# A fused two-layer kernel: p and k laid ahead of f_hl, x made first as the block begins, and unread products in the first turn's waits

## The diff under test

Five things are changed. (1) Where GpSimd lays out p and k for a segment, it does so after it has made the next turn's f_xl and before the four f_hl of this turn, not after them. (2) As the block begins, ScalarE makes f_xh ahead of its first r. (3) GpSimd makes f_xl between the small and the large copy of the first p. (4) The twelve starting increments of semaphores go from ScalarE to the transfer queue's engine, x_in first. (5) TensorE makes four products of weights with weights, which nothing reads, before its first gate product, and in the first turn four more before each of the four waits for an f_gl.

```diff
@@ sync @@
+        sp.sem_inc(x_in, 16)
+        sp.sem_inc(a_ok, NB)
+        ...
+        sp.sem_inc(xt_in, 16)
         sp.wait_ge(c.p_out, 32 * (B // 2) - 16)
         load(1, 1)
@@ gpsimd: lay_p, seg == 0 @@
                 pool.tensor_copy(tok_p[0][:, 1, 0:BLK, :], ...).then_inc(p_begun, 1)
+                input_rest(Slot(0))
                 rest = pool.tensor_copy(tok_p[0][:, 1, BLK:SEG, :]...
@@ gpsimd @@
         lay_p(0)
-        input_rest(Slot(0))
         for n in range(SLOTS - 1):
             gates(Slot(n))
             input_rest(Slot(n + 1))
-            for o in range(NB):
-                hidden_rest(Slot(n), o)
             for seg in range(1, NSEG):
                 if ((seg - 1) * SEGPH + 1) * POINTS // NPH // EACH == n:
                     lay_p(seg)
                     lay_k(seg)
+            for o in range(NB):
+                hidden_rest(Slot(n), o)
@@ scalar @@
-        act.sem_inc(a_ok, NB)
-        ...
-        act.sem_inc(xt_in, 16)
+        input_upper(Slot(0))
         lay_r(0)
-        input_upper(Slot(0))
         lay_r(1)
@@ tensor @@
         def first(s, o):
             def lower_parts(k):
                 if o == 0:
+                    if s.turn is None and s.off == 0:
+                        unread_products(h1_at[1], 4)
                     pe.wait_ge(gl_ok, s.count(NB, k + 1))
+        def unread_products(bank, n):
+            for k in range(n):
+                nc.tensor.matmul(bank[:, :], c.w_hi[:, k, :], c.w_hi[:, 0:NB, :].rearrange("p n d -> p (n d)"), start=True, stop=True)
         pe.sem_inc(h1_mm, NB)
+        unread_products(z1_at[0], 4)
         batch(Slot(0), has_output=False, has_second=False)
```

More of the change, by code:

```diff
@@ L1116, in store_out @@
             sp.dma_start(out[f, :, :].rearrange("(t p) d -> p t d", p=P), res[f % 2][:, :, :]).then_inc(stored[f % 2], 16)
+        sp.sem_inc(x_in, 16)
+        sp.sem_inc(a_ok, NB)
+        sp.sem_inc(b_ok, NB)
+        sp.sem_inc(hh_ok, NB)
+        sp.sem_inc(e_ok, 2 * NB)
+        sp.sem_inc(y_ok, 2)
+        sp.sem_inc(y_out, 16)
+        sp.sem_inc(w_saved, 1)
+        for u in range(2):
+            sp.sem_inc(w_out[u], 16 * G)
+        sp.sem_inc(xt_in, 16)
         sp.wait_ge(c.p_out, 32 * (B // 2) - 16)
```

## The program it belongs to

```python
xn = layernorm(x)
# first layer
k  = rmsnorm(xn per head) * k_norm_w             # 16 heads of 8; q = k, v = -(xn @ W.T)
S  = lam * S; S += beta * k (x) (v - k^T S)      # a recurrence over the tokens, state 8 x 8 per head
o  = q^T S
attn = layernorm(xn @ W.T + o) * o_norm_w + o_norm_b
h  = silu(xn @ w1 * s1) * (xn @ w2 * s2)         # 128 -> 512, weights of -1, 0, 1
h  = gelu(h @ h1 * t1); h = gelu(h @ h2 * t2)    # 512 -> 512, twice
x  = x + attn + (h @ w3) * s3
# second layer
xn = layernorm(x)
q, k, v = xn @ Wq.T + bq, xn @ Wk.T + bk, xn @ Wv.T + bv
scores  = (q k^T) * causal * gamma ** i          # linear attention, 16 heads
x  = x + (scores v) @ Wo.T + bo + xn @ W.T + b + (xn @ V_r) @ C.T
```

## Baseline

| what | value |
|---|---|
| time, median of 3 runs | 832.6 us |
| time of the profiled execution | 828.38 us |
| its span | 826.6 us |
| granted TensorE clock, mean | 0.96 |
| PE busy | 748.4 us (91%) |
| DVE busy | 739.7 us (89%) |
| ACT busy | 593.1 us (72%) |
| POOL busy | 623.3 us (75%) |

### One profiled run, no edit

The page is one execution under the profiler, slowest core; times in us unless marked ns, Lnnn a source line. Parts: engine busy times, 40 slices in busy tenths (PEclk is TensorE's granted clock), DMA queues, the critical chain, the costliest instruction groups (busy, mean ns, idle before and its releaser), DMA issues.

```text
span 826.6 us, 12624 instructions
## 1 busy us (share of the span) xinstructions
PE 748.4 (91%) x3433; PEld 531.5 (64%) x3433; DVE 739.7 (89%) x1396; ACT 593.1 (72%) x1363; POOL 623.3 (75%) x624
## 2 busy tenths in 40 slices
PE   4978887498999999999999999997789999999998
PEld 2444443276787888787887788885346666666665
DVE  6889899899999999999899998999678889899887
ACT  7877876668778878778788778788566556766731
POOL 3677789677776777786977676866879778989883
PEclk9999999689999999999999999999899999999999
DMA  5677655501511416143061161050433221211001
GB/s 163 197 253 248 224 203 193 119 13 41 113 38 48 96 35 140 38 96 82 0 140 39 38 125 41 26 161 13 131 100 94 65 65 52 78 52 39 0 27 39
DMA packets 136068, 75.71 MB, mean 92 GB/s; under 512 B 74826, under 2 KB 118860, under 8 KB 136012
## 3 DMA queue, kind: packets, MB, share of 16 engines
q1 hardware_dynamic: 134956, 74.58, 32.6%
q10 hardware_dynamic: 1056, 0.52, 0.2%
HBM read 39.86 MB, written 33.55 MB: 89 GB/s over the span
## 4 chain that ended last, share of the span: by engine, by line
PE 64%; ACT 8%; POOL 5%; issue 2%; DVE 2%; ACTq 0%; DVEq 0%; POOLq 0%
PE f_ps L2222 15%; PE f_ps L2224 10%; PE f_ps L2261 7%; PE f_ps L2352 6%; PE f_ps L2353 6%; PE f_ps L2229 5%; PE f_ps L2329 4%; ACT L1841 2%; PE f_ps L2259 2%; PE r_rec L2387 1%; PE r_rec L2381 1%; ACT f_a L1841 1%; ACT f_hh L1856 1%; PE r_rec L2371 1%; PE f_ps L2360 1%
## 5 line engine op out<-in xcount | busy, mean ns | idle before, releaser
L1473 POOL TENSOR_TENSOR f_hl<-f_h,f_hh 128x512 fp32r<-128x512 f32 x64 | 82.6, 1297 | 83.7 <-ACT f_hh L1856 83.7
L1595 POOL TENSOR_TENSOR l_kv<-l_qkv 128x1024 f32<-128x1024 f32 x64 | 124.7, 1953 | 20.6 <-PE f_ps L2353 18.6
L2222 PE MATMUL f_ps<-f_gh,w_hi 128*128 128x512 f32 x256 | 103.3, 403 | 6.9 <-POOL f_gl L1473 6.9
L1228 DVE TENSOR_REDUCE r_rec<-r_pg 128x64 f32<-128x576 f32 x128 | 97.4, 761 | 4.8 <-ACT r_pg L1810 0.5
L2222 PE MATMUL f_ps<-f_hh,w_hi 128*128 128x512 f32 x256 | 101.3, 396 | 0.4 <-ACT f_b L1845 0.4
L1276 DVE TENSOR_TENSOR l_qs<-f_ps,l_qd 128x1024 f32<-128x1024 f32 x64 | 78.1, 1221 | 24.3 <-PE f_ps L2353 17.9
L1481 POOL TENSOR_TENSOR f_g<-f_a,f_b 128x512 f32<-128x512 f32 x64 | 82.3, 1299 | 16.2 <-ACT f_b L1845 16.2
L1236 DVE TENSOR_REDUCE r_gain<-r_kw 128x128 f32<-128x512 f32 x128 | 87.8, 686 | 4.4
L1473 POOL TENSOR_TENSOR f_gl<-f_g,f_gh 128x512 fp32r<-128x512 f32 x64 | 82.7, 1306 | 3.3 <-ACT f_gh L1851 3.3
L1851 ACT ACTIVATE f_gh<-f_g 128x512 fp32r<-128x512 f32 x64 | 41.2, 643 | 52.2 <-POOL f_g L1481 51.7
L1283 DVE TENSOR_REDUCE l_o_in<-l_qs 128x128 f32<-128x1024 f32 x64 | 77.2, 1211 | 0.6
(11 more groups left out here) (226 smaller groups left out, 2087.2 us busy)
## 6 DMA issues: line engine op xcount, KB each, us to landing
scratch_xnT<-p_xnT SPq DMA_DIRECT2D x16, 256.0 KB, 2.2
scratch_K<-p_kout SPq DMA_DIRECT2D x16, 256.0 KB, 2.4
scratch_fac<-p_fac SPq DMA_DIRECT2D x16, 256.0 KB, 2.0
scratch_R<-p_rr SPq DMA_DIRECT2D x16, 256.0 KB, 2.9
scratch_P<-p_pp SPq DMA_DIRECT2D x16, 256.0 KB, 2.3
first_x<-scratch_xnT SPq DMA_DIRECT2D x16, 256.0 KB, 2.7
first_xt<-in_L_attn_x_dram SPq DMA_DIRECT2D x16, 256.0 KB, 3.0
scratch_W<-r_w SPq DMA_DIRECT2D x16, 256.0 KB, 4.2
```

What stands on the lines that cost most here:

```text
L1228: dve.tensor_reduce(w, pg[q][:, at, :, :, :], AX.X, ALU.add).then_inc(w_ok, 1)
L1473: pool.tensor_tensor(lower, full, upper.bitcast(F32), ALU.subtract).then_inc(done, 1)
L1595: pool.tensor_tensor(dst, k, v, ALU.mult).then_inc(kv_ok, 1)
L2222: nc.tensor.matmul(bank, c.w_hi[:, weights[k], :], upper[k], start=k == 0, stop=False)
```

## Timing with the edit

New time over old: 0.9954, so close to no change.

| what | before | after |
|---|---|---|
| time, median | 832.11 us (11 runs, 829.4 to 835.21) | 828.06 us (11 runs, 824.56 to 829.45) |
| time of the profiled execution | 828.38 us | 827.42 us |
| its span | 826.6 us | 825.7 us |
| first instruction of the recurrence | 148.54 us | 150.08 us |
| from there to the first scores of the second layer | 435.5 us | 431.1 us |

The ratio of the times is 0.9954, with a 95% interval from 0.9937 to 0.9971: 3.8 us less, between 2.4 and 5.2. That is just under the half per cent.

A forecast was written before the change was run, and what follows sets the result against it. Early turns were taken as bound by TensorE's waits and low clock, the end by VectorE's recurrence. Of 7 us head start, 5.2 counted (3.9 from the scores' wait, 1.3 from the recurrence's), forecasting 827.4 us, between 823.5 and 832.0.

The forecast's parts named there:

- 1.3 us from others: In VectorE's recurrence: of its own 4.3 us of waits for ScalarE, 1.3 us was counted as gain.
- That the head start arrives only in part: At the kernel's end: of about 7 us by which the feed-forward part runs early, 5.2 us counts.
- This wait can be taken back whole: Behind the recurrence, which ends near 584 us: the scores' 3.9 us wait for TensorE can go entirely.
- Unread products ... worth about 1.3 us in the gate products: First feed-forward turn: unread products before the gate products bring TensorE's clock up earlier, saving about 1.3 us.
- 2.2 us behind them: First turn: sixteen unread products hold the clock near full; twelve real products after the last f_gl save about 2.2 us.
- The size of the head start: Feed-forward part, from turn 2 on: it should run about 7 us early.
- the 4.6: Turn 0, the first feed-forward turn: expected share of the head start from earlier f_xl and unread products, 4.6 us.
- where 1.1 was expected: Start of the first turn: f_xl no longer made behind an r copy and ScalarE's increments, about 1.1 us.
- where 3.5 were: Turn 0: expected gain from all unread products, before the gate products and in TensorE's later waits, 3.5 us.
- the 2.6: Turn 1: GpSimd's p and k copies, moved into idle time ahead of f_hl, let f_g start earlier, about 2.6 us.
- In the later turns with a copy ... I count nothing there: Later feed-forward turns with p and k copies: TensorE is bound by its own products, so no gain was counted.
- The way to slower: Low-clock unread products delay real ones and the second layer meets a clock fall: about 837 us; slower had chance 0.07.

## Looking back

### Why the prediction was right on the time and wrong on several of its steps

The prediction was 827.4 us, between 823.5 and 832.0, with faster by over half a per cent as its likeliest outcome. The kernel takes 828.06 us, by the ratio 0.46% less than before: inside the range, just short of that bound. That it came so near is in part luck: the sum took 3.9 us from one wait, which gave nothing, and 1.3 us from others, which gave all of their 4.3 us.

**The main cause.** Before the change VectorE waited 4.3 us, in three places, for ScalarE to copy results (r_w) out of the bank that the recurrence writes next. ScalarE makes these r_w copies at fixed places in the turns of the feed-forward part. The change lets the turns run 5.2 us earlier from turn 2 on, the r_w copies come in time, all of the 4.3 us goes, and from its first instruction to the first scores of the second layer the recurrence takes 431.1 us instead of 435.5. The kernel gains 3.8 us (2.4 to 5.2).

The same shows over all kernels. The table has, from one profile of each and counted from the recurrence's first instruction, by how many us each point comes earlier than before the change. The last column is the gain in the timed runs, with its interval.

| kernel | turn 15 | first scores | third scores | end | timed gain |
|---|---|---|---|---|---|
| the change | 5.2 | 4.4 | 2.6 | 2.4 | 3.8 (2.4 to 5.2) |
| all p and k copies moved, nothing else | 1.6 | 1.7 | 1.9 | 3.6 | 3.1 (2.2 to 4.1) |
| the first p and k copy moved, nothing else | 1.7 | 1.7 | 1.8 | 3.4 | 3.1 (1.9 to 4.1) |
| x made first and the increments moved, nothing else | 2.7 | 2.7 | 2.5 | 2.6 | 3.2 (2.0 to 4.2) |
| the change without the unread products | 5.3 | 4.4 | 5.2 | 5.4 | 5.0 (3.2 to 6.8) |
| the change with six filler products for three | 5.2 | 4.4 | 6.1 | 5.9 | 6.0 (4.0 to 8.0) |
| the order of before, one of four output products left out | 11.7 | 4.2 | 2.6 | 3.8 | 4.4 (2.9 to 5.9) |

Up to 2.7 us the head start of the last turn reaches the first scores whole. Beyond that it stops at 4.2 to 4.4 us, the waits that there were to take away, even with 11.7 us of head start. Behind the first scores the kernels differ again by what TensorE's clock does.

**That the head start arrives only in part: right.** The prediction counted 5.2 us of 7 at the end. Of the 5.2 us of head start that were measured, 4.4 reach the first scores and 2.4 the end of the profile.

**"This wait can be taken back whole": wrong.** The prediction took 3.9 us from VectorE's wait for TensorE behind the recurrence, and only 1.3 us, without a reason for that share, from the recurrence's own waits. It was the other way round. The wait of 3.91 us is 4.00 us in the changed kernel, and the recurrence gave all of its 4.3. The step that failed is to read the whole wait as TensorE being late. The products for the second scores go into the banks that the first scores read, so they cannot begin before these end. Before the change they began 1.9 us after that, since TensorE was still at its filler products; the rest of the wait is the time of the products themselves. The change took back the 1.9 us: TensorE was early and stood idle for 2.81 us. Then it made the products at 1.2 GHz, a pair of passes in 2.04 us instead of 1.02, and lost as much again. With three more filler products in that gap the pair took 1.10 us and the wait fell to 2.21 us, which is what could be taken back: 1.7 us of 3.9. The kernel then took 825.06 us. The interval of that last time overlaps that of the changed kernel.

**"Unread products ... worth about 1.3 us in the gate products" and 2.2 us behind them: right on the clock, too large in size, and nothing at the end.** The granted clock of the first 26.5 us rose from 0.65 to 0.90 with them; without them, but with x made first, it was 0.76. The four ahead of the gate products gave nothing: the last of these begins 7.1 us from the start with them and 7.1 without. The sixteen behind gave the 1.4 us by which turn 1 began earlier. But without all 20 of them the kernel took 826.95 us, ratio 0.9940 (0.9918 to 0.9962) to before, no slower than the change with 0.9954. ScalarE's wait for the recurrence in turn 1 is 1.74 us with them and 0.32 us without: what they win is waited away there, and turn 2 begins at the same 46.2 us. The prediction had the bound, but let it act only at the end of the turns.

**The size of the head start: too large by 1.8 us.** Seven us were expected, 5.2 were measured. Turn 0 gave 3.4 us of the 4.6: x made first 2.0 (2.4 when it was made first alone), where 1.1 was expected, and the unread products 1.4, where 3.5 were. The moved first copy of p and k gave 1.8 us of the 2.6. Where the unread products are absent it gave more: moved alone, 3.3 us at turn 2, since a clock fall in turn 1 went with it.

**"In the later turns with a copy ... I count nothing there": right.** The first copy alone and all seven gave the same ratio, 0.9963, and no later turn became shorter by the copies.

**The way to slower** came in part. The unread products at the start do hold up the first gate product, which could have begun when f_xl was done at 151.73 us and began at 152.50. And the fall of the clock where the second layer begins did come: beside the kernel with six filler products, it costs 1.8 us up to the second scores and 3.5 us up to the third, in one profile of each, and 2.2 us in the timed runs.

**What moves the single profiles.** The two kernels with only p and k copies moved end 3.4 to 3.6 us earlier though their first scores come only 1.7 us earlier. The rest lies at the sixth scores: VectorE waits there 1.1 us for TensorE in them and 2.8 us before the change, where the clock had fallen (a pair of passes in 1.92 us, against 1.02). In five of the eight profiles the clock fell there, in three it did not.

What stays open: what decides in which executions the clock falls at that place, and whether the eleven timed runs of before had more than the 4.3 us of waits that its one profile has.

### What to carry to other kernels

Where two long chains run side by side and one serves the other at fixed places, a head start of the serving one is worth, as it was here, the waits that it takes away and no more. Read both directions of the wait: once the first is gone and only the second shows (here ScalarE for the recurrence, 6.1 us), stop working on the serving chain. A busy share and a chain with 64% for TensorE did not tell the bound: 11.7 us off TensorE's turns gave 4.4. A wait behind the place where the two chains meet has to be followed one step further, to what the awaited engine itself waited for and to how long its own work takes. When work moves earlier, filler products that held the clock at the old place have to be sized again.

The Trainium skill, Perfetto Trace Analysis, "Identifying the Most-Contended Engine", puts the engine with the highest occupancy first, and warns that for TensorE the matmul busy share is not a good measure of how close it is to its peak. Here TensorE stood at 91% and VectorE at 89%, and the run with the shorter turns shows that the higher share did not name the bound.

### What the runs showed of the hardware

- The clock of TensorE fell to 1.2 GHz while it still worked a part of the time: before the change in turn 0, with two products between idle times of 1.82 and 1.58 us, after which a product took 0.79 us instead of 0.47. The sixteen unread products in the same waits held it at 2.4 GHz (real products of 0.39 to 0.50 us).
- In seven of the eight profiles one or two turns take about 1.6 us longer than they take in the others, and not always the same ones: turn 3 before (26.6 us; 25.0 after), turn 12 after (26.6 us; 25.0 before). In the windows view the long turn 3 has a granted clock of 0.93 where the short one has 1.00. One such turn is nearly half of what the whole change gains.
- The same first block took up to 5 us more or less from profile to profile, so a difference of a few microseconds is not to be read from two spans.
- Products of 512 columns followed each other every 0.43 us at 1.2 GHz and every 0.23 us at 2.4. The Trainium skill, TensorE: Matmul & The Clock Gate, "Wait — 56ns, not 53.3ns?", has 426.7 ns and 215.7 ns for back-to-back products; the trace agrees with the first and is some 5% above the second.
